# Second feed-forward products in quarters, gate products between the powers, and attention-weight copies on ScalarE

**Profiler page.** The page is one execution under the profiler, slowest core; times in us unless marked ns, Lnnn a source line. Parts: engine busy times, 40 slices in busy tenths (PEclk is TensorE's granted clock), DMA queues, the critical chain, the costliest instruction groups (busy, mean ns, idle before and its releaser), DMA issues.

```text
span 4854.9 us, 168704 instructions
## 1 busy us (share of the span) xinstructions
PE 4178.6 (86%) x67680; PEld 3601.4 (74%) x67680; DVE 3386.3 (70%) x9400; ACT 2792.7 (58%) x7540; POOL 2066.2 (43%) x2135
## 2 busy tenths in 40 slices
PE   6988979889798887988979888898888989889796
PEld 5877868677686776877768677686776868778685
DVE  5776767766677666776767767678676686767775
ACT  4655646556465564665646556466564655556563
POOL 3634435344353443535335353353533435345361
PEclk8998979989799898997979889798897988989888
DMA  3010110101102011020110201102011020110100
GB/s 116 13 64 24 40 57 12 64 25 40 58 12 69 19 40 58 12 73 16 40 57 12 73 17 43 55 15 70 16 48 50 15 70 16 48 50 23 64 6 20
DMA packets 42273, 196.62 MB, mean 40 GB/s; under 512 B 5744, under 2 KB 20352, under 8 KB 20864
## 3 DMA queue, kind: packets, MB, share of 16 engines
q1 hardware_dynamic: 37120, 181.31, 11.0%
q10 hardware_dynamic: 4352, 4.20, 0.3%
HBM read 181.29 MB, written 4.19 MB: 38 GB/s over the span
## 4 chain that ended last, share of the span: by engine, by line
PE 66%; issue 13%; ACT 8%; DVE 8%; POOL 3%; DMA 1%; SPq 0%; ACTq 0%; POOLq 0%; DVEq 0%
PE bank L857 12%; PE bank L936 6%; PE bank L1029 5%; PE bank L1037 5%; PE bank L1076 4%; PE bank L970 4%; PE bank L1058 3%; PE bank L1241 3%; PE bank L1068 2%; PE bank L888 2%; ACT state_all L520 2%; DVE co L1381 2%; PE bank L1049 2%; PE bank L918 2%; PE bank L1009 2%
## 5 line engine op out<-in xcount | busy, mean ns | idle before, releaser
L857 PE MATMUL bank<-xT,w_part 128*128 128x256 f32 x4096 | 1007.7, 407 | 60.3 <-DVE co L1381 57.7
L857 PEld LDWEIGHTS bank<-xT,w_part 128*128 128x128 f32 x4096 | 828.0, 205 | 208.3 <-DVE co L1381 78.2
L1381 DVE SCALAR_TENSOR_TENSOR co<-bank,conv_w,co 128x253 f32<-128x253 f32 (+2 forms) x2016 | 796.0, 468 | 39.4 <-ACT co L508 39.2
L508 ACT ACTIVATE co<-bank,conv_w 128x256 f32<-128x256 f32 x896 | 365.4, 482 | 472.5 <-PE bank L857 472.0
L324 POOL TENSOR_TENSOR state_all<-state_all 128x512 f32<-128x512 f32 x112 | 141.9, 1267 | 835.5 <-ACT state_all L520 835.5
L970 PE MATMUL bank<-desk 32*32 32x64 f16 (+1 forms) x15360 | 279.1, 192 | 162.5 <-DVE desk L1465 96.4
L577 ACT ACTIVATE desk<-bank 96x256 f16<-96x256 f32 x512 | 193.2, 377 | 380.5 <-PE bank L970 378.9
L1465 DVE STREAM_TRANSPOSE desk<-desk 96x256 f16<-96x256 f16 x512 | 223.3, 436 | 247.9 <-ACT desk L577 240.6
L970 PEld LDWEIGHTS bank<-desk 32*32 32x32 f16 x15360 | 201.1, 96 | 242.3 <-issue 212.3
L936 PE MATMUL bank<-space 128*96 128x128 f32 x1536 | 261.2, 325 | 104.7 <-ACT desk L533 93.4
L1458 DVE SCALAR_TENSOR_TENSOR x_both<-bank,bneg,space 96x128 f32<-96x128 f32 x768 | 214.2, 338 | 171.3 <-PE bank L936 170.3
(11 more groups left out here) (248 smaller groups left out, 10446.8 us busy)
## 6 DMA issues: line engine op xcount, KB each, us to landing
w_part<-in_w_parts SPq DMA_DIRECT2D x160, 1024.0 KB, 4.9
state_all<-in_x SPq DMA_DIRECT2D x16, 256.0 KB, 2.8
x_tok<-in_x SPq DMA_DIRECT2D x16, 256.0 KB, 2.7
out_x<-x ACTq DMA_DIRECT2D x16, 256.0 KB, 2.2
ctx_sb<-in_ctx SPq DMA_DIRECT2D x16, 77.0 KB
w_o<-in_w_o SPq DMA_DIRECT2D x1, 1024.0 KB, 5.1
xwq<-in_xwq SPq DMA_DIRECT2D x1, 512.0 KB, 6.3
xwk<-in_xwk SPq DMA_DIRECT2D x1, 512.0 KB, 6.2
```

The costliest lines, as they stand in the source:

```text
L508: ins = A(co[:, i, :], src[:, j, :], ACT.Copy, scale=conv_w[:, i, CONV - 1:CONV])
L857: ins = MM(bank[GATE_BANKS[q] if n == EARLY else 4 + q][:, T * j:T * j + T], w_part[e][:, k, o:o + DH], xT[:, k, :], start=(k == 0), stop= ...
L1381: v.scalar_tensor_tensor(o, src[:, j, 0:T - late_by], conv_w[:, tile, k:k + 1], o, ALU.mult, ALU.add).then_inc(s["tap_v"], 1)
```

**Timings so far.**

| what | value |
|---|---|
| time, median of 3 (lowest to highest) | 4876.49 us (4873.54 to 4880.48) |
| the profiled execution's own time | 4856.81 us |
| its span | 4854.9 us |
| granted TensorE clock, mean of the span | 0.881 of full speed |
| PE busy | 4178.6 us (86%) |
| DVE busy | 3386.3 us (70%) |
| ACT busy | 2792.7 us (58%) |
| POOL busy | 2066.2 us (43%) |
| chain that ended last | PE 66%, issue 13%, ACT 8%, DVE 8%, POOL 3% |

**Computes.**

```python
# mixer: q, k (3 a token), v (3 a token) = silu(short_conv(x @ W)); beta, g from x @ Wb, x @ Wa
S = S * exp(g)
for i in range(3):
    S = S + b[i] * (k[i] outer (v[i] - k[i] @ S))
o = q @ S
o = rmsnorm(o) * rms_weight * silu(x @ Wg)          # the gate
x = layernorm(x + o @ Wo)
# cross-attention: first softmax feeds a small net that gives a temperature, second softmax gives the weights
attn = softmax(qk / (2 * t))
x = layernorm(x + (attn @ V) @ Wo + bo)
# feed-forward
hidden = x @ W1 + b1
act = relu(hidden + quantum_phase * w_imag * sin(theta + hidden * 0.1) * 0.1)
x = layernorm(x + act @ W2 + b2)
```

**Modification.** Four things are moved. The copies of the transposed attention weights (`exT`) go from DVE, where they stood after the weights in `tail_weights`, to ACT, after its share of part 3. The second feed-forward product is called in pieces: quarters 0 and 1 at the start of step -3, quarter 2 after the first half of the key products, quarter 3 where the whole stood; the wait for the exponentials (`eseg_a`) goes from the head of step -3 to just ahead of the norms. The gate part is cut by banks, and each quarter goes behind one of the powers 0 to 3 of step -2, on PE and on ACT. The first chunk's keys and queries (`stage_kq(b + 1, 0)`) are made inside part 6 on ACT rather than between the feed-forward's evacuations. The store of the output is issued by SP, not by ACT.

```diff
@@ sync
+            def store(b):
+                sp.wait_ge(s["x3_v"], 2 * b + 4)
+                sp.dma_start(out[bass.ds(b, 1)].rearrange("b (t p) d -> (b p) t d", p=P), x3[:]).then_inc(s["stored"], 16)
...
                 load_x(b + 1, x_tok[:], "res_in")
+                store(b)
@@ scalar
+            def first_keys(b):
+                act.wait_ge(s["yln_v"], 3 * TT * b - TT)
+                stage_kq(b, 0)
+
+            def gate_out(b, q):
+                act.wait_ge(s["proj_ps"], PARTS * BANKS * b + BANKS * EARLY + q + 1)
+                A(gate[:, 2 * q:2 * q + 2, :], bank[GATE_BANKS[q]][:].rearrange("p (j t) -> p j t", t=T), ACT.Silu).then_inc(s["raw_a"], 1)
...
                     if front:
                         power(0)
+                        if c == 1 - SLOTS:
+                            gate_out(b, 0)
...
+            def tail_turned(b):
+                for q in range(8):
+                    act.wait_ge(s["eT_ps"], 8 * b + q + 1)
+                    A(exT[:, XG * q:XG * q + XG, :].rearrange("k r q -> k (r q)"), bank[q % 4][0:SK, :], ACT.Copy).then_inc(s["eT_a"], 1)
...
                 evacuate(0)
                 evacuate(1)
-                if more:
-                    stage_kq(b + 1, 0)
                 sine(0)
...
                 part(b + 1, 3)
+                tail_turned(b)
                 part(b + 1, 4)
                 part(b + 1, 5)
                 tail_values(b)
-                part(b + 1, 6, late=lambda: tail_x2(b))
-                tail_ffn(b, more)
+                part(b + 1, 6, mid=lambda: first_keys(b + 1), late=lambda: tail_x2(b))
+                tail_ffn(b)
                 decays(b + 1)
                 act.wait_ge(s["x2b_p"], 2 * b + 2)
                 chunks(b + 1, FIRST_STEP)
-                part(b + 1, EARLY)
-                store(b)
@@ tensor
                     if front:
                         powers(0)
+                        if c == 1 - SLOTS:
+                            part(b, EARLY, banks=(0,))
...
                     if front:
                         powers(1)
+                        if c == 1 - SLOTS:
+                            part(b, EARLY, banks=(1,))
                     if stage:
+                        if c == -SLOTS and mid:
+                            mid(0, 1)
                         dots(q, 0)
+                        if c == -SLOTS and mid:
+                            mid(2)
                     if back:
                         across()
                     if stage:
+                        if c == -SLOTS:
+                            pe.wait_ge(s["eseg_a"], 4 * b + 1)
                         norms_k(q)
                         norms_q(q)
...
                     if stage:
                         if c == -SLOTS and mid:
-                            mid()
+                            mid(3)
                         dots(q, 1)
...
                     if c == -SLOTS:
-                        pe.wait_ge(s["eseg_a"], 4 * b + 1)
                         if mid:
                             pe.wait_ge(s["hid_a"], 4 * b)
...
-                chunks(b + 1, FIRST_STEP, lambda: tail_ffn_out(b, more))
-                part(b + 1, EARLY)
+                chunks(b + 1, FIRST_STEP, lambda *quarters: tail_ffn_out(b, more, quarters))
@@ vector
                 for t in range(TT):
                     v.tensor_tensor(ex[:, half(t), :], ex[:, half(t), :], r_1[:, half(t)].unsqueeze(2).to_broadcast([P, XH, SK]), ALU.mult).then_inc(s["exn_v"], 1)
-                for q in range(8):
-                    v.wait_ge(s["eT_ps"], 8 * b + q + 1)
-                    v.tensor_scalar(exT[:, XG * q:XG * q + XG, :].rearrange("k r q -> k (r q)"), bank[q % 4][0:SK, :], 0.0, None, ALU.max).then_inc(s["eT_v"], 1)
```

More of the change, by code:

```diff
@@ L206, in build @@
             qx_ps qx_a sc_ps qk_a stat_v d_v e1_a esq_a s1_v s2_v r1_v var_v h1_ps h1_a h2_ps h2_a h3_ps
-            lt_v it_a it_v d2_v e2_a se_v rinv_v eT_ps eT_v av_ps exn_v aoT_a x2_ps x2_v x2b_p
+            lt_v it_a it_v d2_v e2_a se_v rinv_v eT_ps eT_a av_ps exn_v aoT_a x2_ps x2_v x2b_p
             x2T_ps x2T_a hid_ps hid_a turn_a rnd_v sin_a q_v act_v x3_ps x3_v stored""".split()
@@ L303, in _ @@
                 load_weights(n)
+            store(BATCHES - 1)
+            sp.wait_ge(s["stored"], 16 * BATCHES + 16)
         @block.gpsimd
@@ new lines, in part @@
+                for q in range(BANKS):
+                    act.wait_ge(s["proj_ps"], PARTS * BANKS * b + BANKS * n + q + 1)
+                    src = bank[4 + q][:].rearrange("p (j t) -> p j t", t=T)
+                    for j in range(2):
+                        i = n * H + 2 * q + j
+                        ins = A(co[:, i, :], src[:, j, :], ACT.Copy, scale=conv_w[:, i, CONV - 1:CONV])
+                    ins.then_inc(s["raw_a"], 1)
+                    if mid and q == 1:
+                        mid()
@@ new lines, in part @@
+                if n > 0 or not first(b):
+                    act.wait_ge(s["add_p"], ADDS * ((PARTS - 1) * b + n))
+                act.wait_ge(s["pad_v"], b + 1)
+                for j in range(POOL_TILES):
+                    i = n * H + H - POOL_TILES + j
+                    for k in range(CONV - 1):
+                        late_by = CONV - 1 - k
+                        ins = A(tap[k][:, j, late_by:], src[:, j, 0:T - late_by], ACT.Copy, scale=conv_w[:, i, k:k + 1])
+                ins.then_inc(s["prod_a"], 1)
@@ L525, in decays @@
+                if late:
+                    late()
             def decays(b):
@@ L643, in step @@
                         power(1)
+                        if c == 1 - SLOTS:
+                            gate_out(b, 1)
                     if state:
@@ L651, in step @@
                         power(2)
+                        if c == 1 - SLOTS:
+                            gate_out(b, 2)
                     if state:
@@ L658, in step @@
                         power(3)
+                        if c == 1 - SLOTS:
+                            gate_out(b, 3)
                     if back:
@@ L726, in tail_x2, with tail_ffn @@
                 A(x2T.rearrange("p k t -> p (k t)"), bank[2][:], ACT.Copy).then_inc(s["x2T_a"], 1)
-            def tail_ffn(b, more):
+            def tail_ffn(b):
                 def evacuate(q):
@@ L756, in tail_ffn @@
                 sine(3)
-            def store(b):
-                act.wait_ge(s["x3_v"], 2 * b + 4)
-                act.dma_start(out[bass.ds(b, 1)].rearrange("b (t p) d -> (b p) t d", p=P), x3[:]).then_inc(s["stored"], 16)
             def between(b, more):
@@ L799, in _ @@
             chunks(0, FIRST_STEP)
-            part(0, EARLY)
             with act.Fori(0, (BATCHES - 1) // UNROLL) as i:
@@ L806, in _ @@
             between(BATCHES - 1, False)
-            act.wait_ge(s["stored"], 16 * BATCHES + 16)
         @block.tensor
@@ L833, in conv_done, with part @@
                     pe.wait_ge(s["prod_a"], parts + 1)
-            def part(b, n, mid=None):
+            def part(b, n, mid=None, banks=range(BANKS)):
                 e = n % 2
@@ L844, in part @@
                         pe.wait_ge(s["vx_v"], 2 * b)
-                for q in range(BANKS):
+                for q in banks:
                     if n > 0:
@@ L1111, in step @@
                         powers(2)
+                        if c == 1 - SLOTS:
+                            part(b, EARLY, banks=(2,))
                     if state and not last:
@@ L1122, in step @@
                         powers(3)
+                        if c == 1 - SLOTS:
+                            part(b, EARLY, banks=(3,))
                     if back:
@@ L1202, in tail_weights @@
                     if q >= 4:
-                        pe.wait_ge(s["eT_v"], 8 * b + q - 3)
+                        pe.wait_ge(s["eT_a"], 8 * b + q - 3)
                     for j in range(XG):
@@ L1210, in tail_values @@
                 for t in range(TT):
-                    pe.wait_ge(s["eT_v"], 8 * b + (XG + 1 if t == 0 else 8))
+                    pe.wait_ge(s["eT_a"], 8 * b + (XG + 1 if t == 0 else 8))
                     for h in range(XH):
@@ L1242, in tail_ffn, with tail_ffn_out @@
                     ins.then_inc(s["hid_ps"], 1)
-            def tail_ffn_out(b, more):
+            def tail_ffn_out(b, more, quarters):
                 pe.wait_ge(s["w_in0"], weights(b, PARTS + 1) if more else FIRST + ROUND * b + 16)
                 pe.wait_ge(s["hid_a"], 4 * b + 4)
-                for q in range(4):
+                for q in quarters:
                     pe.wait_ge(s["act_v"], 4 * b + q + 1)
@@ L1267, in between @@
                     tail_ffn(b, more)
-                    tail_ffn_out(b, more)
+                    tail_ffn_out(b, more, range(4))
                     return
```

**Effect.** The kernel now needs 4.3% less time.

| | before | after |
|---|---|---|
| time, median (lowest to highest) | 4875.01 us (4870.97 to 4880.48) | 4663.11 us (4652.36 to 4677.55) |
| ratio, 95% interval | 1 | 0.9567 [0.9538, 0.9595] |
| span of the profiled execution | 4854.9 us | 4650.6 us |
| granted clock, mean | 0.881 | 0.901 |

The change gains 4.3%, 212 us, where 116 us were forecast. By the spans it is 204.3 us, or 13.6 us in each of 15 passages from one sequence to the next.

A forecast was written before the change was run, and what follows sets the result against it. No engine was taken as full: PE carries the chain and waits for DVE and ACT. Copies 3.3 us plus 10.9 + 2.4 - 5.9 - 2 - 1 = 4.4 us give 7.7 us in 15 passages: 4876 - 116 = 4760 us, range 4690 to 4835.

The forecast's parts named there:

- the second feed-forward product: Step -3: its first quarters fill PE's 6.23 us wait for ACT's exponentials, and 2.4 us of product time comes back; 8.6 us.
- the first keys: Now made in part 6 on ACT: they delay the feed-forward by about 1 us a passage, an estimate.
- the two waits: PE between sequences: 3.28 us for DVE's convolution before part 4, 6.23 us for ACT's exponentials ahead of step -3; both filled.
- the gate products: Step -2: 4.63 us after power 0 filled, 5.9 us laid bare, 2 us of slow clock; 3.3 us lost a passage.
- the copies: Ahead of part 4: DVE reaches its convolution without them, so PE's 3.28 us wait goes; 3.3 us gained a passage.
- the chunk steps: From the first product with the state to the first output projection, untouched by the change: forecast difference 0 us.

**Why the forecast had the direction and missed the size.**

**The main cause.** Two waits of PE between two sequences were filled, each with more time lost behind it than its own length, and their gains add up. With only the second feed-forward product put into pieces ahead of its old place the kernel took 4775.4 us against 4866.0 (ratio 0.9813); with only the attention-weight copies moved to ACT it took 4794.3 us (0.9848); with both, 4701.4 us against 4873.1 (0.9644). The whole change has 0.9567. What is left, 0.8%, is the gate split and the first keys: with the gate alone put back as one block the kernel took 4681.2 us (0.9617, so 0.5% lost), and with the keys alone put back 4667.6 us (0.9585, within the noise). With the gate split as its only change it took 4836.3 us against 4873.1 (0.9920); that gain lies in the chunk steps, as shown below. The forecast saw the two waits; it put the whole at 7.7 us a passage where the traces give 13.6. Three of its terms were mis-sized by about 2 us or more: the gate products, charged 3.3 us and costing 0.6; the copies, 3.3 us where 5.4 came; and the chunk steps, put at nothing, which became 1.9 us shorter.

**The copies: half-sized.** The forecast took the wait of 3.28 us ahead of part 4 and let the 64 products behind it cost what they had cost. Over 15 passages the stretch from the last transposition to the attention values went from 19.3 to 13.9 us, and with the copies alone moved it was 13.9 us too. So the term was 5.4 us, not 3.3: 3.7 us of wait ahead of the products, and 1.7 us inside them. In the kernel before, DVE stayed behind through parts 4 and 5: it was busy for 18.65 of the stretch's 19.3 us. In three passages the granted clock was 1.00 throughout, the level of 2.4 GHz, and PE still needed 15.6 us for products that take 14.0 us in the kernel after. The difference there is PE waiting for the convolution to clear the next bank, in short waits of 0.74, 0.74 and 0.46 us. In the other twelve the clock was low at first after the wait (0.90 over the 15.6 us of one such passage) and the waits inside were short (0.23 us). With the copies moved both are gone: the clock is 1.00 in all 15. The timeline of the weight loads of the kernel after has all 64 in one row with no wait:

```profile
1179.60 13.68 PEld L871 LDWEIGHTS bank<-xT,w_part 128*128 128x128 f32 x64
```

So DVE, being late, held PE up in those three passages at later releases too, and not at the first alone. PE's busy time hides this (14.81 of 15.60 us). Windows of the kernel after show where the time came from; columns are the stretch, its length, the busy times of PE, weight load, DVE, ACT and POOL, the granted clock, the DMA share and GB/s:

```profile
1173.90:1179.90 6.00, 5.53 (x33) 5.18 (x34) 6.00 (x14) 5.66 (x14) 3.57 (x4) 0.72 0.12 48
1179.70:1193.60 13.90, 13.90 (x66) 11.93 (x64) 13.31 (x36) 8.67 (x22) 4.15 (x5) 1.00 0.23 77
```

While PE transposes (first row), ACT makes the copies and DVE is in its convolution already, so it is ahead when the products begin (second row). The Trainium skill, on its page Perfetto Trace Analysis (section "Identifying the Most-Contended Engine"), says that the busy share of matmuls is a poor measure of how close PE is to its limit, since they are pipelined, and that the weight loads are to be looked at. That agrees here: in a passage at full clock the products fill 14.81 of 15.60 us before, the weight loads 11.83, and 11.93 of 13.90 after.

**The second feed-forward product: the wait right, the clock's part mostly in another place.** Filling the wait of 6.23 us and getting 2.4 us of slow clock back in the product was forecast as 8.6 us. The stretch went from 19.6 to 11.9 us, 7.7 us: idle time from 6.2 to 0.2 us, busy time from 13.4 to 11.7, at a mean granted clock of 0.65 or 0.66 before and 0.86 or 0.87 after in every passage. But the product itself gave back 0.2 us and not 2.4. Its 32 matmuls alone, in the same 15 windows, before and after:

```profile
sum 294.68, PE 141.41 PEld 114.23; mean PE 9.43 PEld 7.62
sum 178.95, PE 138.16 PEld 104.24; mean PE 9.21 PEld 6.95
```

Most of the other 1.5 us came from the key products (3.05 to 2.15 us a passage) and the norms (1.48 to 1.00), which now run behind the slow part. The time at the low clock got shorter, from some 7.8 us of PE's work to some 3.4 in the passages shown, but it now lies on the product's first two quarters. PE does not pause ahead of them; it works on the decay products there, with the weight loads busy for 0.47 of 1.80 us (columns as above):

```profile
1221.50:1223.30 1.80, 1.80 (x6) 0.47 (x4) 1.77 (x3) 0.00 (x0) 0.73 (x1) 1.00 0.69 291
1223.30:1225.00 1.70, 1.70 (x6) 1.40 (x6) 1.67 (x5) 1.37 (x2) 0.00 (x0) 0.57 0.00 0
```

The Trainium skill, on its page TensorE: Matmul & The Clock Gate (section "What's actually happening"), says that a gate sets the array's clock, 1.2 or 2.4 GHz, by how busy PE has lately been; that agrees with the lower mean clock of the stretch with the pause of 6.2 us. Why the clock also falls behind the decay products, no run here shows. The pieces alone gave 6.6 us; the first keys, moved away from the sines, gave the last 1.0 us, as the run with the keys put back shows (12.9 us).

**The first keys: the charge was wrong.** The forecast let them delay the feed-forward by 1 us. ACT does stand 1.84 us in part 6 for the sum they wait on. But when it comes to the last products of part 6 it waits for PE again, 0.69 us, so it has caught up, and the stretch from the attention values to the last decay product, in which the feed-forward begins, takes 29.1 us before and 29.3 after, the mean of 15 passages. With the keys put back the time was 4667.6 us, not told apart from 4663.1.

**The gate products: charged 3.3 us, cost 0.6.** This is the step with the largest error of the sum that was written down. The forecast counted one wait as filled (4.63 us), one pause as new (5.9 us) and 2 us for a slow clock. The new pause is there, 5.93 us in the trace after. But with the block in place PE had more waits in that stretch than the one ahead of the second power: 1.45 and 0.30 us between the later ones, and, in every third passage up to the twelfth, 0.9 to 2.9 us ahead of the first; with the 4.63 that is 6.9 us in the mean (21.3 us long, 14.5 busy). After, the idle time is 6.8 us: what the pause added, the other waits gave back. And the clock had been low there before (0.66 in the second window below), so the split could lose only little: busy time rose by 0.7 us, not 2. Windows of the two kernels, before with the block first and the powers behind it:

```profile
1299.30:1306.20 6.90, 6.90 (x34) 5.79 (x32) 4.41 (x15) 2.70 (x5) 3.73 (x4) 1.00 0.58 190
1306.20:1320.20 14.00, 7.59 (x201) 6.46 (x200) 4.79 (x18) 6.16 (x16) 4.11 (x4) 0.66 0.07 21
```

After, the pause and then powers and gate quarters mixed:

```profile
1235.20:1241.20 6.00, 0.07 (x4) 0.04 (x4) 4.42 (x15) 1.80 (x5) 2.83 (x3) 0.67 0.13 39
1241.20:1256.00 14.80, 14.61 (x232) 11.59 (x232) 4.70 (x17) 7.32 (x16) 5.01 (x5) 0.79 0.28 91
```

The block filled the first stretch and left half of the second empty; the split does the reverse.

The mean covers two kinds of passage. In eleven of the fifteen the split costs nothing: 20.7 us where the block took 20.8. In every third one up to the twelfth it takes 25.3 us where the block took 22.7. There the kernel's loop, which works on three sequences a turn, begins a new turn just ahead of step -2, and ACT stands 2.8 us, for nothing that the profile shows, before the work that leads to the copy for the second power. PE then waits 2.4 us for that copy's transpose, and its products behind run at a lower clock. One such passage, the whole stretch and ACT's row in it:

```profile
948.77:974.09 25.32, 16.75 (x232) 13.12 (x232) 9.15 (x32) 9.09 (x20) 7.84 (x7) 0.66 0.20 66
957.39 1.28 ACT L559 ACT_TABLE_LOAD   x1 [2.83 <-issue]
```

So nearly all of what the split costs where it stands comes from those four passages.

**The chunk steps: not seen at all.** The forecast took the steps that the change does not touch as constant. They went from 120.2 to 118.2 us a passage. With the gate put back as one block they took 120.2 us again, and with the split alone 117.5. In all, three kernels with the split had 117.5 to 118.2, five without it 119.8 to 120.8. The work in them is the same; two passages of each kernel, by windows, show that the clock goes with it. Before:

```profile
434.50:555.20 120.70, 116.52 (x2908) 104.15 (x2904) 91.31 (x297) 78.72 (x244) 68.41 (x75) 0.96 0.04 12
735.00:858.00 123.00, 117.94 (x2908) 105.41 (x2903) 91.28 (x297) 79.00 (x244) 68.42 (x75) 0.94 0.04 12
```

After:

```profile
418.50:533.40 114.90, 111.84 (x2911) 100.30 (x2903) 90.78 (x296) 78.32 (x244) 68.49 (x75) 1.00 0.04 13
701.80:822.80 121.00, 116.10 (x2906) 103.91 (x2904) 91.39 (x296) 78.40 (x243) 68.46 (x75) 0.96 0.04 13
```

Over all 15 passages of both kernels, those at a full clock take 114 to 116 us, the others 118 to 124. The three kernels with the split have six, six and seven passages at a full clock, the five without it none to two.

In the others the clock falls to 0.50, the level of 1.2 GHz, once or twice, for some 6 to 10 us. In most cases PE has just waited, some 0.9 to 1.8 us, for nothing that the profile shows. One wait in the kernel before, 78 us into a passage, and the windows from it on:

```profile
1117.60 0.37 PE L970 MATMUL bank<-desk 32*32 32x64 f16 x19 [1.67 <-issue]
1116.00:1118.00 2.00, 0.40 (x20) 0.35 (x20) 1.01 (x5) 0.26 (x1) 1.76 (x4) 1.00 0.01 4
1121.00:1124.00 3.00, 3.00 (x39) 2.44 (x38) 1.08 (x5) 1.51 (x7) 0.70 (x1) 0.50 0.00 0
```

These waits return at nearly the same place in every third passage. In the first passage of each three the kernel before has one some 44 us in, and the kernel after has none of 0.9 us or more; all five of those passages in the kernel after run at a full clock. That the split brings more such passages is shown by undoing it and by making it alone. What PE waits for there, and why the split moves it, is open. This part of the gain is luck: nothing in the change or in the forecast aimed at it.

**Left open.** The store issued by SP in place of ACT, the fifth thing that the change moves, was not tried alone. The kernel with both the copies and the pieces had it too, and its interval of 0.9621 to 0.9666 holds the product of the two alone, 0.9664, so no run shows a gain of the store's own.

**What to carry to other kernels.**

Where the profile shows PE waiting, price the wait and also the products behind it: compare their time with the same number of equal products elsewhere in the trace, since a late engine that cost 3.7 us at first cost 5.4 us in all. Then ask whether the slow stretch goes or moves: for the second feed-forward product the same comparison promised 2.4 us and 0.2 came, because the low clock moved onto its first pieces. When work is cut up and spread over a serial chain, list all the waits of that stretch, before and after, and not only the largest one; a block that covers one pause and pieces that cover several others can come out even. Look at single passages too, since a mean can hide two kinds: here the split cost nothing in eleven passages and 2.6 us in each of four. Gains in separate waits of the same chain added up here (1.5% and 1.9% alone, 3.6% together), so the parts can be tried one by one.

**What the runs showed of the hardware that was not expected.**

The chunk steps, with the same instructions in every passage, took between 114.5 and 123.8 us within one execution of the changed kernel, with the granted clock between 1.00 and 0.93; with the gate products split ahead of them the mean was 2 us shorter. The Trainium skill, on its page TensorE: Matmul & The Clock Gate (section "What's actually happening"), calls the moment at which the clock rises variable from run to run for the same kernel; here it shows from passage to passage of a single run: after a fall some 77 us into the sixth passage of the changed kernel the clock was back after about 7 us, and after one at the same place in the ninth after about 9.

ACT's copies of the transposed weights, 77x512 elements from PSUM, took 0.593 us each, the median of 128; DVE's had taken 0.680 us. With the copies alone moved, ACT was busy for 70.6 us more over the execution and DVE for 79.7 us less. So the move cost ACT less than it saved DVE.
